# Two layers of normalised convolution: the accumulating stores of the second layer divided into rows 0-47 and 48-56, its filter tables issued from ScalarE's queue

**Profiler page.** The page is one execution under the profiler, slowest core; times in us unless marked ns, Lnnn a source line. Parts: engine busy times, 40 slices in busy tenths (PEclk is TensorE's granted clock), DMA queues, the critical chain, the costliest instruction groups (busy, mean ns, idle before and its releaser), DMA issues.

```text
span 5944.8 us, 108642 instructions
## 1 busy us (share of the span) xinstructions
PE 5164.0 (87%) x43848; PEld 3729.7 (63%) x43848; DVE 4578.8 (77%) x5377; ACT 4027.8 (68%) x2541; POOL 1191.9 (20%) x735
## 2 busy tenths in 40 slices
PE   1989898989989894699799799799899799799798
PEld 0434343434434342588688788788788688688688
DVE  6989898989989866677577677677677678577576
ACT  2767676675767672677577677677677678577675
POOL 0000000000000001133233233233233233233233
PEclk9999999999999997899899899899999899899899
DMA  7979798988879664899999999999999999999997
GB/s 273 390 286 403 289 372 320 359 332 332 360 295 395 251 248 124 144 175 169 174 173 169 175 172 172 177 171 168 178 174 172 176 174 173 171 175 176 171 175 126
DMA packets 1311457, 1353.69 MB, mean 228 GB/s; under 512 B 542778, under 2 KB 1101114, under 8 KB 1233722
## 3 DMA queue, kind: packets, MB, share of 16 engines
q0 software_dynamic: 667008, 540.98, 43.0%
q1 hardware_dynamic: 624034, 660.56, 40.2%
q10 hardware_dynamic: 19872, 144.71, 6.1%
HBM read 803.24 MB, written 538.84 MB: 226 GB/s over the span
## 4 chain that ended last, share of the span: by engine, by line
DMA 35%; SPq 13%; DVE 5%; PE 3%; issue 3%; ACT 1%; POOLq 0%; ACTq 0%; DVEq 0%; POOL 0%
DMA out_dram<-c_xr 27%; SPq L869 11%; DMA c_x<-out_dram 6%; PE c_tps L1163 3%; SPq L975 2%; DVE c_xr L1124 2%; DMA c_tt<-bias_scratch 2%; DVE c_z L1090 2%; DVE c_feat L1117 1%; ACT c_xr L1080 0%; ACT c_z L1058 0%; PE c_cps L1142 0%; PE c_cps L1144 0%; PE c_cps L1143 0%; ACT c_feat L1071 0%
## 5 line engine op out<-in xcount | busy, mean ns | idle before, releaser
L1163 PE MATMUL c_tps<-c_feat,c_tt 123*128 123x256 f16 (+1 forms) x20736 | 2432.4, 276 | 363.6 <-DMA c_tt<-bias_scratch 180.1
L1163 PEld LDWEIGHTS c_tps<-c_feat,c_tt 123*128 123x128 f16 (+1 forms) x20736 | 2017.0, 99 | 664.9 <-issue 146.5
L508 PE MATMUL b_ps<-b_xq,w0main 128*128 128x512 bf16 x9168 | 2002.7, 381 | 150.1 <-ACT b_haloq L442 150.1
L508 PEld LDWEIGHTS b_ps<-b_xq,w0main 128*128 128x128 bf16 x9168 | 891.9, 97 | 1256.0 <-ACT b_haloq L442 131.2
L1017 POOL DMA_DIRECT2D out_dram<-c_xr x576 | 1098.0, 1906 | 2511.6 <-DVE c_xr L1124 1982.2
L1124 DVE TENSOR_SCALAR c_xr<-c_tps 57x1024 f32<-57x1024 f32 (+1 forms) x576 | 699.3, 1214 | 838.4 <-DMA out_dram<-c_xr 558.6
L1058 ACT ACTIVATE c_z<-c_x,c_rs 128x976 f16<-128x976 f32 x576 | 1152.0, 2000 | 237.8 <-DMA c_x<-out_dram 153.0
L1090 DVE SCALAR_TENSOR_TENSOR c_z<-c_x,c_rs,c_z 128x976 f16<-128x976 f32 x576 | 1104.3, 1917 | 124.8 <-ACT c_z L1058 109.6
L1080 ACT ACTIVATE c_xr<-c_tps 57x1024 f32<-57x1024 f32 (+1 forms) x576 | 636.9, 1106 | 812.8 <-DMA out_dram<-c_xr 537.1
L450 ACT ACTIVATE b_q<-b_ps,q_bias 128x1024 int8<-128x1024 f32 x512 | 567.2, 1109 | 600.2 <-PE b_ps L508 570.8
L1142 PE MATMUL c_cps<-w_high,c_z 128*128 128x128 f16 x4608 | 806.9, 220 | 64.7 <-DVE c_z L1090 43.5
(11 more groups left out here) (140 smaller groups left out, 1399.3 us busy)
## 6 DMA issues: line engine op xcount, KB each, us to landing
out_dram<-b_x POOLq DMA_DIRECT2D x128, 2048.0 KB, 8.0
out_dram<-c_xr POOLq DMA_DIRECT2D x512, 456.0 KB, 19.5
c_x<-out_dram SPq DMA_DIRECT2D x224, 976.0 KB, 26.3
b_stream<-in_x_dram SPq DMA_DIRECT2D x168, 1024.0 KB, 10.0
b_x<-in_x_dram ACTq DMA_DIRECT2D x138, 1024.0 KB, 9.1
b_x<-in_x_dram SPq DMA_DIRECT2D x138, 1024.0 KB, 8.9
c_tt<-table_scratch SPq DMA_DIRECT2D x64, 576.0 KB
c_x<-out_dram SPq DMA_DIRECT2D x32, 944.0 KB, 24.8
```

The costliest lines, as they stand in the source:

```text
L508: last = pe.matmul(ps[:, g % 3, j, :], k.w0main[:, y, d, :, :].rearrange("p o r -> p (o r)"), row(2 * i + j + y - 1)[:, d:d + W], start=(y ...
L1163: last = pe.matmul(tps[:, s % 2, o % 4, :], tt[0:rows, o, tp, 2 * d:2 * d + 2, :].rearrange("k w m -> k (w m)"), feat[0:rows, (e * N + i) ...
```

**Timings so far.**

| what | before |
|---|---|
| median of three runs (lowest to highest) | 5975.08 us (5948.3 to 5999.08) |
| the profiled execution: its own time, its span | 5946.39 us, 5944.8 us |
| second layer: first and last eviction of a result tile | 2443.4 us, 5935.4 us |
| TensorE busy over the span | 5164.0 us (87%) |
| VectorE, ScalarE, GpSimd busy | 77%, 68%, 20% |
| GpSimd's queue, all accumulating and plain stores | 667008 packets, 540.98 MB, 43.0% of 16 DMA engines |
| SyncE's queue | 624034 packets, 660.56 MB, 40.2% |
| chain of waits, share of the span: store of `c_xr` / x1 issue (L869) / x1 load / table load | 27% / 11% / 6% / 2% |
| issue of one store by GpSimd, shortest and median | 1057 ns, 2007 ns |
| issue of one table part by SyncE (L975), shortest, median, longest | 311 ns, 332 ns, 12212 ns |

**Reference program.**

```python
# x: (8, 32, 512, 512) float32
x = x + _L0_conv_ref(_gn(x), w0, b0)     # 16-group norm, quantised 3x3 convolution over 32 channels
x = x + _L1_conv_ref(_gn(x), w1, b1)

def _L1_conv_ref(x, conv_w, conv_b):     # K = 5
    feat = jnp.einsum('bihw,oi->bohw', x, conv_w) + conv_b[None, :, None, None]
    filt = jnp.einsum('kh,bchw,lw->bckl', Ph, feat, Pw)      # 5x5 pooled means: one filter per image and channel
    inp = feat.reshape(1, B * C, H, W)
    w = filt.reshape(B * C, 1, K, K)
    out = jax.lax.conv_general_dilated(inp, w, window_strides=(1, 1), padding=p,
                                       feature_group_count=B * C)      # depthwise, 5x5
    return out.reshape(B, C, H, W)
```

**Change tried.** Each accumulating store becomes two, of rows 0-47 and of rows 48-56 (48-55 in the last block of an image), on the same queue and the same semaphore, whose counts double. The table loads leave SyncE's program, with their waits, and stand in ScalarE's, after its eviction of every second tile in the last block of an image; that eviction has already waited for TensorE.

```diff
+        def load_table(eng, p, e, g):            # body as before, sp.dma_start -> eng.dma_start
...
-                        load_table(p, e, g)
+                        load_table(sp, p, e, g)
                 for s in range(STEPS):
-                    if pointwise and j == N and s in (2, 4):
-                        sp.wait_ge(band_done, count(p, e, TILES, TILES - STEPS + s) + START)
-                        load_table(p, e + 1, s // 2 - 1)
                     if s == 6 and pointwise and (j + 2 < N or another(p, e)):
                         load_x1(sp, p, e, j + 2)
-                    if pointwise and j == N and s == STEPS - 1:
-                        for g in (2, 3):
-                            sp.wait_ge(band_done, count(p, e, TILES, TILES - STEPS + 2 * g + 2) + START)
-                            load_table(p, e + 1, g)
...
-                    pool.dma_start(out[e::2][p, 4 * s:4 * s + 4, r0:r0 + n, :].rearrange("c h w -> h c w"),
-                                   xr_rows(m, 0, n), accum_op=ALU.add).then_inc(stored[m % XR_SLOTS], 16)
+                    for lo, hi in ((0, SPLIT), (SPLIT, n)):
+                        pool.dma_start(out[e::2][p, 4 * s:4 * s + 4, r0 + lo:r0 + hi, :].rearrange("c h w -> h c w"),
+                                       xr_rows(m, lo, hi), accum_op=ALU.add).then_inc(stored[m % XR_SLOTS], 16)
...
-            eng.wait_ge(stored[m % XR_SLOTS], count(p, e, TILES // XR_SLOTS * 16, m // XR_SLOTS * 16) + 16)
+            eng.wait_ge(stored[m % XR_SLOTS], count(p, e, TILES // XR_SLOTS * 32, m // XR_SLOTS * 32) + 16)
...
                         act.activation(res, conv, ACT.Identity, scale=1.0 / FS).then_inc(odd_out, 1)
+                        if pointwise and j == N and s % 2:
+                            load_table(act, p, e + 1, s // 2)
```

More of the change, by code:

```diff
@@ L949, in loads_of @@
             return p * (N * Q * 16) + ((e * N + j) // 2 + 1) * (Q * 16)
+        def load_table(eng, p, e, g):
+            for a in range(2):
+                for lo, hi in ((0, SPLIT), (SPLIT, ROWS_IN)):
+                    src = table_d[e:nb:2][p, a, 8 * g * TROW + lo:8 * (g + 1) * TROW]
+                    src = bass.AP(tensor=src.tensor, offset=src.offset, ap=[[1, hi - lo], [1, 8 * TROW]])
+                    dst = tt[ROWS_IN * a + lo:ROWS_IN * a + hi, 8 * g:8 * g + 8, :, :, :]
+                    eng.dma_start(dst.rearrange("k o t w m -> k (o t w m)"), src).then_inc(t_loaded[g], 16)
+            eng.dma_start(tt[MAIN:EDGE + 1, 8 * g:8 * g + 8, :, :, :].rearrange("k o t w m -> k o (t w m)"),
+                         bias_d[0:2, e::2, :, :][:, p, 8 * g:8 * g + 8, :]).then_inc(t_loaded[g], 16)
         def load_x1(eng, p, e, j):
@@ L966, in load_last_edge @@
                              bias_d[2:3, e::2, :, :][:, p, :, :]).then_inc(edge_loaded, 16)
[L968 to L977, removed]
             def group(p, e, j, pointwise, banded):
@@ L1016, in group @@
                     pool.wait_ge(even_out, count(p, e, TILES, m + 1) + START)
-                    pool.dma_start(out[e::2][p, 4 * s:4 * s + 4, r0:r0 + n, :].rearrange("c h w -> h c w"),
-                                   xr_rows(m, 0, n), accum_op=ALU.add).then_inc(stored[m % XR_SLOTS], 16)
+                    for lo, hi in ((0, SPLIT), (SPLIT, n)):
+                        pool.dma_start(out[e::2][p, 4 * s:4 * s + 4, r0 + lo:r0 + hi, :].rearrange("c h w -> h c w"),
+                                       xr_rows(m, lo, hi), accum_op=ALU.add).then_inc(stored[m % XR_SLOTS], 16)
             run(pool, group)
             for m in range(XR_SLOTS):
-                pool.wait_ge(stored[m], nb * (TILES // XR_SLOTS) * 16 + 16)
+                pool.wait_ge(stored[m], nb * (TILES // XR_SLOTS) * 32 + 16)
         def positions(e, j, part):
```

**Effect.** Run time went down by 5.1%.

The changed kernel took 5670.76 us (median of 4 runs, 5669.24 to 5673.04); the kernel before, beside it, 5977.76 us. The ratio is 0.949, with a 95% interval of 0.9449 to 0.9531: 5.1% faster. The profiled executions have spans of 5944.8 us and 5669.2 us.

A forecast was written before the change was run, and what follows sets the result against it. The prediction took second-layer stores, landing late for four result tiles, to set the pace; some 115 us from stores plus 150 us from tables, ScalarE's issues inside its slack, gave about -265 us: 5710 us, range 5570 to 5860.

The forecast's parts named there:

- That the stores bound the second layer: Second layer, 3492 us for 576 tiles: stores set the pace, both evictions idling over 530 us until an earlier store landed.
- The round of a tile: Second layer: 19.5 us landing, about 1.2 us eviction, 2.0 us issue and hand-over, 23 to 24 us round four result tiles.
- The rival: DMA engines, not latency, are the limit and doubled DMAs cost more than larger packets save; about 6050 us, slower-by-over-1% chance 0.04.
- That 48 rows behave as 56 do and the 9-row part costs little: Second-layer stores: 48 rows should behave as 56, landing in 12.7 us; 9 rows keep the costly form for a sixth of bytes.
- two issues cost GpSimd about what one did: GpSimd's two store issues for a tile were to cost about what one did, with GpSimd mostly idle.
- larger packets: Named only in passing, in the case against the change: larger packets save the DMA engines something; no size given.
- The size of the store term, 115 us: Second layer: divided stores gain 0.2 us a tile times 576 tiles, some 115 us, against about 5.75 us a tile before.
- 5.5 to 5.6 us for a tile after the change: Second-layer time for a tile once four result tiles no longer bind and TensorE does, against about 5.75 us outside image boundaries.
- nine tiles in 45 us: Stretch with 56-row stores before the change: nine tiles pass in 45 us, TensorE busy 97%, read as the unbound pace.
- a margin for a DMA share: Second-layer tile time set at 5.5 to 5.6 us since the clock is not full everywhere and DMA stays near 95% busy.
- The table term, 150 us: Seven image boundaries: table loads from ScalarE end most of the 180 us wait for tables, of which 150 us counted.
- The strongest way to the other side: ScalarE's issues block behind limiting DMA engines as SyncE's do, up to 12 us; about 6050 us, slower-by-over-1% chance 0.04.

**Why the prediction was right in its total and wrong in its parts.**

The prediction was 5710 us, a gain of 265 us: 115 us from stores that no longer hold back the tiles, 150 us from tables that no longer arrive late. Measured: 5670.76 us against 5977.76 us, 307 us gained, ratio 0.949 (0.9449 to 0.9531). The total was in the range of 5570 to 5860 us, but the division between the parts was wrong: the divided stores alone gained 320 us, and the moved tables took 22 to 35 us of it back. Two errors of opposite sign covered each other, which was luck.

**The main cause, as the runs show it.** A store of n rows uses only as many of the 16 DMA engines as the largest number up to 16 that divides n. This is inferred from the counts of 8-byte packets that the store leaves on idle engines, which it gives to the packet: 507904 in the kernel before, 16384 in the changed one, 1638400 with the cut after row 47, 18432 with one store of 56 rows. 57 rows are 3 x 19: three engines carry the 228 packets of 2048 bytes, and the store lands after 19.4 us. At TensorE's pace of 5.3 us a tile, four result tiles in rotation leave it 19.1 us beside eviction (1.2 us) and hand-over (0.8 us), so it came just too late for some half of the tiles, and a tile took 5.68 us. 48 rows go over all 16 engines and 9 rows over 9; both have landed 9.6 us after the first issue, and TensorE sets the pace at 5.28 us a tile. The 8-byte packets, 9% of the engines' time in the second layer before, went too, and ScalarE's wait for x1 fell from 153.0 to 7.8 us when the stores alone were divided; how much of the gain this is was not separated. The division of the stores alone took 5633.42 us against 5953.53 us, which is 320 us gained. Cut after row 47 instead of 48, with 47 rows on one engine, the kernel took 13846.31 us (GpSimd then also kept the stores of only two tiles in flight, which by the estimate from its landing time doubled the time for a tile); with one undivided store of 56 rows (the 57th row left out) it took 5655.79 us.

**That the stores bound the second layer: right.** The evictions' waits on stores fell from 558.6 and 537.1 us to 65.3 and 23.4 us, and to 6.4 and 6.2 us with the stores alone divided. The round of a tile was put at 23 to 24 us, with 2.0 us for the issue beside the 19.5 us to landing; landing is counted from the start of the issue, so it was 21.5 us. The rival, that the DMA engines have no time to spare since they are shown busy at 95% and more, and that twice as many DMAs make it worse, fell: after the change they are shown busy at 98% in a stretch where TensorE never stops. That load had no part is not shown, since part of the old load were the 8-byte packets.

**That 48 rows behave as 56 do and the 9-row part costs little: right**, and so was the estimate that two issues cost GpSimd about what one did (1.83 us for the pair, 2.01 us before). The reason given only in passing, larger packets, was wrong: the data packets have 2048 bytes in every kernel. What the store queue lost are 491520 packets of 8 bytes, those of idle engines.

**The size of the store term, 115 us: too small.** Alone it was worth 320 us. The step that failed is "5.5 to 5.6 us for a tile after the change". Blocks 2 to 8 of each image went from 5.68 to 5.28 us a tile, 180 us in 448 tiles, where the forecast had 0.2 us a tile. The "nine tiles in 45 us" of the stretch with 56-row stores, 5.0 us a tile, were nine issues of which the first began before it, at 2793.4 us, and the last at 2836.6 us: 5.4 us apart. The number to take was TensorE's busy time for a tile, 60 matmuls: 43.82 us for 495 of them there and 130.32 us for 1476 among 57-row stores, 5.3 us in both. I added a margin for a DMA share that was no limit. Faster stores also shortened the boundaries: with the stores divided and the tables left where they were, the wait for tables fell from 180.1 to 113.4 us, most likely because the tables, and the x1 loads ahead of them in SyncE's queue (26.2 us to landing before, 20.8 us with the stores divided), moved faster.

**The table term, 150 us: wrong.** The prediction counted the end of a wait as a gain. Moving the tables alone gained 38 us (5915.26 us against 5953.53 us), and on top of the divided stores it cost 22 to 35 us: 35 us by 5667.93 and 5670.76 us with it and 5633.42 us without, on different chips, and 22 us by one store of 56 rows with it, on the same chip as the division alone. TensorE's wait for tables, 113.4 us with the stores divided, ended, and ScalarE's wait for x1 rose from 7.8 to 170.1 us: the 42.7 MB of tables need DMA time in a boundary in which the first loads of the next image need it too. Loads of x1 landed in 41.2 us beside tables from ScalarE's queue, and in 23.4 us where tables stood in SyncE's queue behind them. With the tables after image 0 left out, the kernel took 5513.78 us; 154 us is what their loading costs beside the 5667.93 us of the changed kernel, bytes and issues together, and of the two queues tried neither returns it.

**The strongest way to the other side, about 6050 us with ScalarE blocked by its own issues:** a table issue of ScalarE took 2.23 us at the longest, not 12 us. What came in its place was ScalarE waiting for x1. The doubled count of DMAs cost GpSimd nothing.

**What to carry to other kernels.**

Look at the number of rows (partitions) of each DMA before its bytes: for these accumulating stores, a number with a large divisor up to 16 spreads over the engines, one like 57 (3) or 47 (1) does not, and one DMA of 57 rows is better two of 48 and 9. Other kinds of DMA were not tried. A count of very small packets far above what the data needs is the sign of it on a page. The end of a wait is not a gain by itself. When a wait for a transfer is to be removed by issuing it earlier or elsewhere, ask which other transfer of that stretch will give up the time: the bytes stay.

**What the runs showed of the hardware that was not expected.**

- The cost of a bad row count is not gradual: 47 rows against 48 is 13846.31 us against 5670.76 us, with the DMA engines busy only 33%. The 36 us to landing are one part of it; the other is that GpSimd had the stores of only two tiles in flight, and issued the next within 1 us after the earlier of them had landed.
- Idle engines of such a store are given 8-byte packets, one for each 2048-byte packet of a working engine (inferred, as above). Their median is 8 to 9 ns, but 507904 of them made 5146 us of engine time, 9% of the 16 engines' in the second layer. GpSimd's issue is longer with them: 2.01 us for 57 rows on 3 engines, 1.06 us for 56 rows on 14.
- The DMA busy share did not tell a limit: 100% in the stretch where a tile took 5.6 us, with the 8-byte packets in it, and 98% where it took 5.29 us.
- TensorE's granted clock fell where it waited: 0.67 of the full 2.4 GHz, between its two levels of 1.2 and 2.4 GHz, from 3020 to 3300 us in the kernel with the cut after row 47, where TensorE was busy 90 of 280 us; 1.00 in the stretch of the changed kernel where it never stopped.
